# A recommendation tower: one buffer of gathered rows, six late tables, and TensorE's program written out without its loop

### What is the reference?

```python
e = jnp.stack([tbl_0[ids[:, 0]], ..., tbl_25[ids[:, 25]]], axis=1)          # 512 x 26 x 128
combined = jnp.concatenate((dense_features[:, None, :], e), axis=1)         # 512 x 27 x 128
interactions = jnp.einsum('bfd,bgd->bfg', combined, combined)
z = jnp.concatenate((dense_features, interactions[:, iu, ju]), axis=1)      # 128 + 351 pairs
h = jnp.concatenate([z, r_dense_features], axis=1)
h = jnp.maximum(h @ W_top1 + b_top1, 0.0)                                   # 607 -> 512
h = jnp.maximum(h @ W_top2 + b_top2, 0.0)                                   # 512 -> 256
y = h @ W_top3                                                              # 256 -> 1
```

### What was edited?

Six tables are late in place of four, so that tiles 1 to 3 gather 14 tables each in place of 16; the first tile still gathers 20. The gathered rows have one buffer of 20 columns: a gather of the next tile waits until the group that held its column has been turned. The first pair of tables arrives in two DMAs and is looked up one table after the other, with masks of one table, and three upper parts ahead of the first lower part. The last pair of each look-up stage is packed straight from its banks by VectorE and ScalarE, before it is copied to `known`. Lower parts of late tables are made at other places in VectorE's program, and two groups of the next tile are turned together in two places. TensorE's loop and its branches are gone; the four tiles are written out one after the other, and the matmuls that only kept TensorE busy in the last tile are left out. The dense rows of the first layer are read from xT.

```diff
-EARLY, LATE = 6, 4
+EARLY, LATE = 6, 6
 RESIDENT = EARLY + LATE
 GATHERED = TABLES - RESIDENT
 
-
-GROUPS = [[(f, 4, 1 + RESIDENT + f) for f in (0, 4, 8, 12)] + [(GATHERED, LATE, 1 + EARLY)]] + [
-    [(f, n, 1 + RESIDENT + f) for f, n in ((0, 4), (4, 4), (8, 4), (12, 3), (15, 1))]] * (TILES - 1)
+COLUMNS = LATE + GATHERED
+FIRST_SLOT = 1 + EARLY
+
+FIRST_GROUPS = [(0, 4), (4, 4), (8, 4), (12, 4), (16, 4)]
+LATER_GROUPS = [(6, 4), (10, 4), (14, 3), (17, 2), (19, 1)]
...
-EARLY_GROUPS = {0: [0], 1: [1, 2], 2: [3, 4]}
+EARLY_GROUPS = {0: [0], 1: [1, 2, 3], 2: [4]}
...
+    def masks_to(step):
+
+        return step + min(step, single)
...
-        emb = sb("emb", [P, COLUMNS[0] + COLUMNS[1], D])
+        ids_sb = sb("ids_sb", [P, ids.shape[1]], I32)
+        emb = sb("emb", [P, COLUMNS, D])
...
-        look_banks = [half_bank, l1_bank, half_bank, half_bank, l1_bank]
+        look_banks = [l1_bank, half_bank, l1_bank] * 2
...
+        def made_single(r, k):
+
+            i = r * single + k
+            return mask[:, i // 2 % MASKS, i % 2, :]
...
+        dense_slot = xT[:, :, :, 0].rearrange("d j q -> d q j")
...
-            for b in range(EARLY_PAIRS):
-                n = 2 * n_rows[2 * b] * D
-                sp.dma_start(table[:, b, 0:n], early[b]).then_inc(s_table[b], 16)
-                if b == 0:
-                    sp.dma_start(ids_h[:, 2:, :], other_ids.partition_broadcast(P)).then_inc(s_other_ids, 16)
+            n = single * D
+            for r in range(2):
+                sp.dma_start(raw(r), early[0][:, r * n:(r + 1) * n]).then_inc(s_table[r], 16)
+            sp.dma_start(ids_h[:, 2:, :], other_ids.partition_broadcast(P)).then_inc(s_other_ids, 16)
+            for b in range(1, EARLY_PAIRS):
+                sp.dma_start(table[:, b, 0:2 * n_rows[2 * b] * D], early[b]).then_inc(s_table[1 + b], 16)
...
+            for t in range(1, TILES):
+                column = COLUMNS + (t - 1) * GATHERED - LATE
+                for g, (first, n) in enumerate(LATER_GROUPS):
+
+                    turned = [h for h, (c, m) in enumerate(groups(t - 1)) if c < first + n]
+                    pool.wait_ge(s_tr, NG * (t - 1) + turned[-1] + 1)
+                    for c in range(first, first + n):
                         nc.gpsimd.indirect_dma_start(
-                            out=gathered_rows(t)[:, f, :], out_offset=None, in_=gathered[f],
-                            in_offset=bass.IndirectOffsetOnAxis(ap=ids_sb[:, column + f:column + f + 1], axis=0),
-                        ).then_inc(s_gather[t][g], 16)
+                            out=emb[:, c, :], out_offset=None, in_=gathered[c],
+                            in_offset=bass.IndirectOffsetOnAxis(ap=ids_sb[:, column + c:column + c + 1], axis=0),
+                        ).then_inc(s_gather[g], 16)
...
+            def look_up_first():
+
+                for r in range(2):
+                    pe.wait_ge(s_high, r + 1)
+                    for k in range(single):
+                        pe.wait_ge(s_mask, r * single + k + 1)
+                        nc.tensor.matmul(looked(r), split(high, r)[:, k * D:(k + 1) * D], made_single(r, k),
+                                         start=(k == 0), stop=False)
+                        if k == AHEAD - 1:
+                            pe.wait_ge(s_low, r + 1)
+                        for i in range(0 if k == AHEAD - 1 else k, k + 1) if k >= AHEAD - 1 else ():
+                            nc.tensor.matmul(looked(r), split(low, r)[:, i * D:(i + 1) * D], made_single(r, i),
+                                             start=False, stop=(i == single - 1)).then_inc(s_used, 1)
...
+            def turn_next(p, g):
+
+
+                first, n = LATER_GROUPS[g]
+                if g >= T_BANKS:
+                    pe.wait_ge(s_pack[g - T_BANKS], p)
+                pe.wait_ge(s_gather[g], p * (16 * n))
+                turn(first, n, g)
...
+            for b in range(EARLY_PAIRS):
+                if b == 0:
+                    look_up_first()
+                else:
+                    if b == 2:
+
+                        pe.wait_ge(s_known, 2)
+                    look_up(b)
+                for g in EARLY_GROUPS[b]:
+                    turn_first(g)
+
+            pe.wait_ge(s_known, 4)
+            pe.wait_ge(s_known_first, 1)
+            for g in range(NG):
+                pe.wait_ge(s_pack_first[g], 1)
+            pe.wait_ge(s_last_act, 1)
+            pe.wait_ge(s_last_dve, 1)
+            pe.wait_ge(s_w1sum, 1)
+
+            for p in range(1, TILES + 1):
...
+                pe.wait_ge(s_l1_free_act, p)
+                pe.wait_ge(s_l1_free_dve, p)
                 for n in range(HID1 // P):
-                    layer1(n, w1_sum, known[:, 0, t * P:(t + 1) * P], False)
-                if last:
-                    keep_busy(BUSY_BEFORE_PAIRS)
-                else:
-                    turn(t + 1, 0)
+                    layer1(n, w1_sum, dense_slot, False)
                 for k in range(K_TILES):
-                    if k == K_TILES - 1:
-                        pe.wait_ge(s_pick_dve, t + 1)
-                    else:
-                        pe.wait_ge(s_pick_act, t * 2 + k + 1)
-                    if k == 0 and t >= 1:
-
-                        pe.wait_ge(s_y, t)
+                    pe.wait_ge(s_pick[k], p)
+                    if k == 0:
+
+                        pe.wait_ge(s_y, p)
                     nc.tensor.transpose(pt_bank[k][0:K_PAIRS, 0:P], pairs_s[:, k, :],
                                         ident[:]).then_inc(s_ptr, 1)
                     if k == 0:
-                        if last:
-                            keep_busy(BUSY_AMONG_PAIRS)
-                        else:
-                            turn(t + 1, 1)
-                pe.wait_ge(s_pair_act, t * 2 + 1)
+                        if p < TILES:
+                            turn_next(p, 0)
+                            turn_next(p, 1)
...
+                if p < TILES:
+                    turn_next(p, 2)
+                    turn_next(p, 3)
...
+                if p < TILES:
+                    turn_next(p, 4)
+                    if p == 1:
                         for b in range(EARLY_PAIRS, len(PAIRS)):
+                            if b == EARLY_PAIRS + 2:
+
+                                pe.wait_ge(s_known, 6)
                             look_up(b)
-                    ready(t + 1)
-
-            pe.wait_ge(s_ident, 1)
-            keep_busy(WARM_UP)
-            for b in range(EARLY_PAIRS):
-                if b == 2:
-
-                    pe.wait_ge(s_known, 2)
-                look_up(b)
-                for g in EARLY_GROUPS[b]:
-                    turn(0, g)
-            ready(0)
-
-            with nc.tensor.Fori(0, TILES) as i:
-                products()
-                for t in range(TILES):
-                    with nc.tensor.If(i == t):
-                        after_products(t)
+
+                        pe.wait_ge(s_known, 8)
+                        pe.wait_ge(s_last_act, 2)
+                        pe.wait_ge(s_last_dve, 2)
+
+                    pe.wait_ge(s_pack[3], p)
+                    pe.wait_ge(s_pack[4], p)
...
+            def mask_first(r, k):
+                i = r * single + k
+                if i >= 2 * MASKS:
+                    dve.wait_ge(s_used, i - 2 * MASKS + 1)
+                row = row_id[single] + k
+                nc.vector.tensor_scalar(made_single(r, k), ids_h[:, r, :], col_sb[:, row:row + 1], None,
+                                        ALU.is_equal).then_inc(s_mask, 1)
...
+            def take_last(b, t):
+
+                dve.wait_ge(s_used, masks_to(first_step[b + 1]))
+                nc.vector.tensor_copy(*pack_looked(2 * b)).then_inc(s_last_dve, 1)
+
+            def keep_last(b):
+                nc.vector.tensor_copy(*keep_looked(2 * b)).then_inc(s_l1_free_dve, 1)
...
+            for r in range(2):
+                for k in range(single):
+                    mask_first(r, k)
+                    if k == AHEAD - 1:
+                        lower_part(r)
+            dve.wait_ge(s_other_ids, 16)
...
+            take_last(EARLY_PAIRS - 1, 0)
+            pack_group(0, 4)
+            keep_last(EARLY_PAIRS - 1)
+            late_masks = [(b, k) for b in range(EARLY_PAIRS, len(PAIRS)) for k in range(n_rows[2 * b])]
+            lower_part(EARLY)
+            lower_part(EARLY + 1)
+            for b, k in late_masks[:MASKS_AHEAD]:
                 make_mask(b, k)
-                if k in (0, 1):
...
+                    lower_part(EARLY + 3)
+                    for b, k in late_masks[MASKS_AHEAD:]:
                         make_mask(b, k)
-                        if b > EARLY_PAIRS and k in (0, 1):
-                            lower_part(2 * b + k)
-                    dve.wait_ge(s_used, first_step[-1])
-                    nc.vector.tensor_copy(*pack_looked(RESIDENT - 2)).then_inc(s_known_dve, 1)
```

(102 more changed lines are left out.)

123 lines of the change are left out of this document (51 added, 72 removed).

### What does the profiler show before the change?

The page is one execution under the profiler, slowest core; times in us unless marked ns, Lnnn a source line. Parts: engine busy times, 40 slices in busy tenths (PEclk is TensorE's granted clock), DMA queues, the critical chain, the costliest instruction groups (busy, mean ns, idle before and its releaser), DMA issues.

```text
span 116.4 us, 3395 instructions
## 1 busy us (share of the span) xinstructions
PE 91.4 (79%) x1508; PEld 80.7 (69%) x1508; DVE 58.5 (50%) x99; ACT 39.3 (34%) x70; POOL 71.1 (61%) x74
## 2 busy tenths in 40 slices
PE   4902899999999195999987950799975799947993
PEld 4802578888888194898977940789944599647990
DVE  0026999999997002743999820028420183305121
ACT  5006060650981950523037020006630058302121
POOL 2777777778777776776778777777777720000000
PEclk9996579999999959999999996569999999999999
DMA  2899999999211121221211121221121110000000
GB/s 55 215 418 410 391 409 426 367 397 360 65 45 48 51 70 51 52 61 45 58 38 45 45 69 52 51 68 45 45 65 48 45 45 0 0 0 0 0 0 1
DMA packets 4059, 13.55 MB, mean 116 GB/s; under 512 B 1553, under 2 KB 1553, under 8 KB 3410
## 3 DMA queue, kind: packets, MB, share of 16 engines
q1 hardware_dynamic: 1730, 8.95, 20.3%
q0 software_dynamic: 2176, 4.46, 13.9%
q10 hardware_dynamic: 144, 0.01, 0.1%
HBM read 13.42 MB, written 0.00 MB: 115 GB/s over the span
## 4 chain that ended last, share of the span: by engine, by line
PE 66%; issue 11%; DVE 11%; DMA 6%; ACT 3%; SPq 1%; DVEq 0%; ACTq 0%
PE prod L276 13%; PE prod L311 12%; PE bank L297 12%; PE bank L276 12%; PE prod L376 7%; DMA table<-in_early 6%; PE bank L291 5%; DVE low L433 4%; DVE mask L424 3%; PE bank L384 2%; ACT xT L498 1%; DVE inter_s L459 1%; DVE xT L415 1%; PE prod L350 1%; PE bank L304 1%
## 5 line engine op out<-in xcount | busy, mean ns | idle before, releaser
L257 POOL DMA_INDIRECT emb<-in_tbl,ids_sb x64 | 65.4, 1021 | 20.7 <-issue 19.2
L424 DVE TENSOR_SCALAR mask<-ids_h,col_sb 128x1024 fp32r<-128x1024 int16 (+1 forms) x42 | 28.0, 717 | 5.7 <-DMA ids_h<-in_first_ids 5.4
L311 PE MATMUL prod<-xT 128*27 128x27 f32 x1024 | 14.1, 209 | 13.1 <-issue 10.3
L276 PE MATMUL prod<-mask,high 128*128 128x512 f32 (+1 forms) x48 | 19.4, 405 | 5.2 <-ACT high L511 5.2
L311 PEld LDWEIGHTS prod<-xT 128*27 128x27 f32 x1024 | 12.5, 120 | 15.1 <-issue 14.5
L276 PE MATMUL prod<-mask,low 128*128 128x512 f32 (+1 forms) x48 | 19.2, 400 | 0.4 <-DVE low L433 0.4
L459 DVE STREAM_TRANSPOSE inter_s<-prod 128x288 f32<-128x288 f32 (+1 forms) x8 | 4.6, 612 | 27.0 <-PE prod L311 27.0
L276 PEld LDWEIGHTS prod<-mask,high 128*128 128x128 f32 x48 | 9.8, 205 | 6.8 <-issue 5.5
L433 DVE TENSOR_TENSOR low<-table,high 128x1024 fp32r<-128x1024 f32 (+1 forms) x10 | 12.7, 1273 | 2.8 <-ACT high L511 2.8
L511 ACT CAST high<-table 128x1024 fp32r<-128x1024 f32 (+1 forms) x10 | 10.5, 1099 | 10.4 <-DMA table<-in_early 10.4
L276 PE MATMUL bank<-mask,low 128*128 128x384 f32 (+1 forms) x36 | 13.0, 362 | 1.1 <-DVE low L433 1.1
(11 more groups left out here) (44 smaller groups left out, 77.0 us busy)
## 6 DMA issues: line engine op xcount, KB each, us to landing
table<-in_early SPq DMA_DIRECT2D x3, 1024.0 KB, 12.4
w_sb<-in_weights SPq DMA_DIRECT2D x1, 1792.0 KB, 19.4
table<-in_late SPq DMA_DIRECT2D x2, 640.0 KB, 8.8
ids_h<-in_other_ids SPq DMA_DIRECT2D x1, 1024.0 KB, 9.7
emb<-in_tbl,ids_sb POOLq DMA_INDIRECT x64, 2.9
table<-in_late SPq DMA_DIRECT2D x2, 512.0 KB, 12.6
ids_h<-in_first_ids SPq DMA_DIRECT2D x1, 256.0 KB, 5.0
known<-in_dense_t SPq DMA_DIRECT2D x1, 256.0 KB, 15.0
```

Source lines behind the costliest of these rows:

```text
L257: nc.gpsimd.indirect_dma_start(out=gathered_rows(t)[:, f, :], out_offset=None, in_=gathered[f], in_offset=bass.IndirectOffsetOnAxis(ap=ids ...
L276: mm = nc.tensor.matmul(looked(r), split(part, r)[:, k * D:(k + 1) * D], made(step, b)[:, r % 2, :], start=(k == 0 and part is high), stop ...
L311: mm = nc.tensor.matmul(prod[SLOT_PITCH * q:SLOT_PITCH * q + SLOTS, i, 0:SLOTS], x, x, start=True, stop=True)
L424: nc.vector.tensor_scalar(made(step, b), ids_h[:, 2 * b:2 * b + 2, samples(b)], col_sb[:, row:row + 1], None, ALU.is_equal).then_inc(s_mas ...
```

### What were the times without the change?

| what | before |
|---|---|
| time of the profiled execution | 118.24 us |
| its span | 116.4 us |
| granted TensorE clock, mean | 0.927 |
| TensorE busy (matmul) | 91.4 us, 79% |
| VectorE busy | 58.5 us, 50% |
| ScalarE busy | 39.3 us, 34% |
| GpSimd busy | 71.1 us, 61% |
| longest "issue" waits of TensorE before the products, four in all | 10.3 us |
| gathers: median from issue to landing | 2.9 us |
| instruction queues | 9 packets, 0.12 MB |

### Faster or slower?

The kernel now needs 9.6% more time.

The changed kernel takes 131.8 us (median of 10 runs, 129.6 to 134.4) against 119.3 us before (10 runs, 118.3 to 120.4): slower, 12.5 us more, with a ratio of 1.096 (95% interval 1.088 to 1.104). Its profiled execution took 132.2 us, with a span of 130.4 us.

What follows compares the result with a forecast made beforehand. TensorE was taken to bound the kernel, with holes. Front -0.9, late look-ups and turn-round +7.2 -0.4 -4.1 -1.2, later -2.5 -1 +1.9, half the transposes' saving: -1.3; a quarter less gather wait: -1.8, 116.9 us, range 114.0 to 119.8.

Steps and rivals of the forecast that it cites:

- the two additional late tables: Late look-ups: 40 more matmuls at 0.18 us, +7.2 us, less 0.4 for VectorE's lower parts coming earlier.
- The loop's removal: TensorE's turn-rounds: 4.59 us becomes about 0.5, saving 4.1; 1.66 and 1.40 become some 0.3 each, saving 2.5.
- clock and refetching: Second products: clock stays up without idle before them, start slightly later, -1.2 us; third products: no refetching breaks, -1.
- its other side: Product blocks: the straight program's fetch stalls inside them, about 121 us; slower by over 0.5% had chance 0.19.
- the look-ups ended: Front: splitting the first pair starts early look-ups near 8.5 us; VectorE's single masks leave 1.3 us gained at their end.
- The one buffer: Tile 3's fourteen gathers start once tile 2 is turned, finishing at 97.3 us against 95.4 wanted: +1.9 us.
- packing the last early pair straight from its banks: Before the first products: reading that pair from its banks shortens 3.2 us to about 1.3.
- a start near 54: Late look-ups start near 54 us, 0.9 earlier than before, because TensorE waits for the 33rd gather in tile 1's fourth group.

### Why was the prediction wrong?

The prediction had 116.9 us, 1.8 us faster than before, with a range of 114.0 to 119.8. The kernel takes 131.8 us, 12.5 us slower than before and 14.9 us more than predicted.

**The main cause of the 12.5 us is the two additional late tables,** which are looked up for tiles 1 to 3 at the end of the first tile. The late look-ups took 22.6 us instead of 14.1. With four late tables again and nothing else undone, the changed kernel took 124.1 us instead of 131.8, and its ratio to the kernel before fell from 1.096 to 1.040, which is 6.7 us, over half of the loss. This term was in the prediction, at 6.8 us net (7.2 for 40 matmuls of 0.18 us, less 0.4). The stretch grew by 8.4 us: TensorE was busy in it for 20.6 us instead of 13.0, and stood 2.0 instead of 1.1 us for masks and lower parts. The mechanism was right, the size 1.6 us short. What failed was most of what was to pay for it.

**The loop's removal was the failed step.** The time between two rounds of TensorE's loop, a turn-round, was 4.59, 1.66 and 1.40 us. The prediction booked 4.1 us of the first and 2.5 of the other two as saved, and another 2.2 us for clock and refetching, 8.8 us in all. The turn-rounds did go. In their place each block of products, written out, stops once: 1.18, 2.19, 1.73 and 2.37 us. The four blocks took 20.4 us in sum where they had taken 17.6. Written out in the kernel before, with nothing else changed, the loop's removal gave 120.3 us against 119.0 by medians and a ratio of 0.993 (0.985 to 1.002), no clear gain. Put back into the changed kernel, the loop cost at most 2 us (133.5 us against 131.8). The prediction did name these stalls as its other side, but gave a slower kernel only 0.19, and 121 us. The fourth block shows it best: in its round of the loop it took 3.11 us, the prediction's sum has no term for it, and written out it took 5.32 us. The trace of before had a warning: its first block, the only first pass through that code, had a gap of 1.28 us and took 5.5 us.

The chip's traffic points to what the gap is. This is the DMA of the changed kernel from 110 to 120 us, in 40 slices of 0.25 us:

```profile
DMA  0900000000000000000000003000000000000002
GB/s 0 246 17 0 0 0 0 0 0 0 0 0 0 0 0 0 0 0 0 0 0 0 0 0 66 0 0 0 0 0 0 0 0 0 0 0 0 0 0 66
...
q8 instruction: 2, 0.03, 1.3%
```

A packet of the instruction queue (16 KB: two are 0.03 MB) moves at 116.05 us, in the middle of the products, and the gap runs from 116.42 to 118.79. The same was read for every gap of over 1 us in a product block of three kernels (us):

| kernel | packet moves | gap | from packet to end of gap |
|---|---|---|---|
| changed | 46.50 | 47.95 to 49.12 | 2.6 |
| changed | 84.05 | 84.48 to 86.67 | 2.6 |
| changed | 100.55 | 101.62 to 103.35 | 2.8 |
| changed | 116.05 | 116.42 to 118.79 | 2.7 |
| before | 42.30 | 43.80 to 45.08 | 2.8 |
| before, loop written out | 41.90 | 43.52 to 44.58 | 2.7 |
| before, loop written out | 70.95 | 71.80 to 73.57 | 2.6 |
| before, loop written out | 87.50 | 88.99 to 90.14 | 2.6 |
| before, loop written out | 100.90 | 101.47 to 103.35 | 2.5 |

The gaps are 1.1 to 2.4 us long, but all end 2.5 to 2.8 us behind their packet: the sooner TensorE stops behind the packet, the longer it stands. That is what a wait for the code of that packet looks like. A block is 256 matmuls and 256 weight loads in the trace's counts and leaves TensorE in about 3 us where it doesn't stop, so this is the place where code is used up fastest; packets that move in the layers have no gap of over 1 us behind them. Nor has the fourth round of the loop, in which no packet moves near the products (a single wait of 0.77 us there). It stays an inference: no run took the fetch away alone, and in the second round of the loop in the kernel before a packet moves at 73.70 us, 0.2 us into the block, with no such gap behind it.

The Trainium skill (Runtime: NRT & Kernel Launch, Instruction fetch mechanics) says that code comes in blocks of 16 KiB, that crossing a block's end is "mostly hidden", and that a taken branch can stall the fetch, for which reason kernels prefer to be unrolled. The packets agree with the size, and the 4.59 us with the branch: a packet moved in it, and none in the 1.66 and 1.40 us. For matmuls of 27 columns the traces do not agree with the hiding.

**The order of the first tile's groups was not looked at.** The change turns the fourth group of gathered rows before the look-up of the third pair of early tables. Its last gather was issued at 27.39 and landed at 33.37 us, while tables and weights came in at some 380 GB/s; TensorE stood 5.2 us, and its matmuls then came every 0.43 us instead of 0.23 for 2.5 us more, at a granted clock of about 0.5. The prediction has no term for this. Turned after the look-up instead, the kernel took 127.8 us instead of 131.8, and the look-ups ended at 36.6 us, 0.6 earlier than before, where the prediction had 1.3. The prediction checked the gathers of tile 1 and tile 3 and never those of tile 0, for which the change itself had moved the moment of need forward. It also took GpSimd's issues as they stood before: the 33rd gather, issued at 47.78 us there, came at 49.53 in the changed kernel and at 51.54 with the group turned later, where TensorE stood 2.3 us for it.

**The first layer's read was not priced.** The change lets the dense rows come from xT, where samples that follow one another in a matmul are 128 floats apart, and a matmul takes at least 393 ns in place of 275. The eight matmuls of a tile took 1.98 us at a clock of 1.00, where they had taken 1.13. With the dense rows read from their own tensor again, the kernel took 129.9 us (ratio 1.086 instead of 1.096, 1.2 us, with intervals that overlap). The Trainium skill (SBUF — State Buffer, Door 1: The DMA port swizzle) gives SBUF lines of 16 bytes and a penalty for each access that goes to a new one; the 393 against 275 ns agree with it, though no run here changed the distance in steps.

**The one buffer cost nothing in the changed kernel, where the prediction had 1.9 us.** GpSimd waited 19.1 us during the late look-ups and began tile 3's gathers at 91.0 us. The chain that the prediction put behind that, thirteen issues and a landing in 18 us, was sized well: the thirteenth was issued 15.7 us behind the first. But TensorE was so late itself that it never waited for it. Waits for gathers come back once the rest is mended. With four late tables, the old order of groups and the old dense read together the kernel took 122.9 us (1.032, 1.026 to 1.038), and TensorE waited 8.5 us for gathers: 3.1 of them behind the single buffer, and 5.4 in the front and in tile 0, where GpSimd had waited for no column but issued its 33rd gather 4.2 us later than before.

**The account in sum:** 8.8 us for the loop that did not come, 4.0 for the order of the groups, 1.6 for the late tables and 1.2 for the dense read, less the 1.9 us of gather wait that did not come, make 13.7 of the 14.9 us. It is rough, since these parts do not simply add.

**What was right:** packing the last early pair straight from its banks brought the way from the last look-up to the products from 3.2 to 1.65 us, 1.6 us less, where the prediction had 1.9. Two readings of the old trace were a little off. The first look-up matmul ran at 10.93 us, not at 12.95, where it went on after a wait; and the first late one ran at 54.32, so that a start near 54 is 0.3 us earlier and not the 0.9 that was booked.

### What carries over to other kernels?

Take the speed of straight code from a first pass, never from a later round of a loop: a block of 256 short matmuls ran in 3.1 us in the loop's last round and in 4.4 to 5.6 us when written out, so a loop's turn-round must cost more than the gap that unrolling puts into each copy. When a change moves a consumer ahead, look up in the old trace when what it consumes lands, before adding up savings. And savings that lie on one chain do not add: here three parts undone gave 13.5 us one by one and 8.9 us together by medians, since TensorE then met the next limit, the gathers.

### What did the runs show of the hardware?

- A TensorE program written out stops inside runs of very short matmuls: 1.1 to 2.4 us once in each block of 256 matmuls and 256 weight loads. The nine stops that were read, one of them in a loop's first pass, end 2.5 to 2.8 us after a packet of the instruction queue has moved. Over the look-ups, with a matmul each 0.17 to 0.23 us, the chain has none.
- Behind such a gap the granted clock often fell, not always: to 0.50 over the first layer of tiles 1 and 3 in the changed kernel with its old dense read, where the gaps were 2.11 and 2.38 us; in tile 1 of the changed kernel with its fourth group turned later it was 1.00 behind a gap of 2.46 us. At 0.50 the eight matmuls took 2.01 us instead of 1.16, so a gap can cost 0.85 us beyond its length.
- With its loop written out the kernel before was less steady: 116.0 to 125.9 us over ten runs, against 118.4 to 120.0 over thirteen with the loop.
- A matmul of 128 columns whose moving operand takes one float from every 512 bytes took 393 ns in place of 275 at full clock.
- A gather issued while tables stream in landed after 5.98 us; the median of all gathers is 2.9. It varies: TensorE's wait before the third early look-up was 3.4 us in one kernel with the changed order of groups and 6.3 in another.
- GpSimd's issues of gathers aren't of one length, and the change alone moved them: the first 20 took 23.0 us of its time in the kernel before and 25.2 to 26.6 us in the changed kernel and the five made from it, with one issue of up to 4.27 us where the longest had been 1.52.
